# Phase C of a fused transformer kernel: scores of four heads per step in four row tiles, with a new order of the steps

**Profiler page.** The page is one execution under the profiler, slowest core; times in us unless marked ns, Lnnn a source line. Parts: engine busy times, 40 slices in busy tenths (PEclk is TensorE's granted clock), DMA queues, the critical chain, the costliest instruction groups (busy, mean ns, idle before and its releaser), DMA issues.

```text
span 1086.4 us, 24192 instructions
## 1 busy us (share of the span) xinstructions
PE 788.4 (73%) x8244; PEld 469.0 (43%) x8244; DVE 662.1 (61%) x1764; ACT 442.1 (41%) x906; POOL 467.3 (43%) x668
## 2 busy tenths in 40 slices
PE   4368888797979788616887549988888872398860
PEld 2134444444444343313544326766666651155440
DVE  4566898988889984421333335687888664033237
ACT  1005766655666566412333222333233211143326
POOL 6533042736456634434333311155565556333334
PEclk9999999998989899856999866998898885599995
DMA  8786321323141300403999260001110005099938
GB/s 324 140 304 201 90 89 32 117 60 100 42 101 61 71 4 6 166 12 98 344 352 317 89 212 29 29 29 47 41 38 5 6 6 176 22 355 341 327 132 273
DMA packets 112111, 140.91 MB, mean 130 GB/s; under 512 B 20569, under 2 KB 72764, under 8 KB 111760
## 3 DMA queue, kind: packets, MB, share of 16 engines
q1 hardware_dynamic: 103824, 131.50, 38.0%
q0 software_dynamic: 8192, 8.15, 2.5%
HBM read 105.13 MB, written 43.25 MB: 137 GB/s over the span
## 4 chain that ended last, share of the span: by engine, by line
PE 39%; issue 19%; DVE 19%; POOL 8%; DMA 7%; ACT 5%; SPq 1%; POOLq 0%; ACTq 0%; DVEq 0%
PE bank L1435 8%; PE bank L1393 6%; DVE bmax L1179 6%; PE bank L1643 5%; PE bank L1397 4%; PE bank L1479 4%; PE bank L1628 3%; DMA expert_out<-probs,out_row 3%; POOL expert_out L795 3%; POOL bucket L776 3%; DVE xres L1285 2%; PE bank L1593 2%; ACT xn L899 2%; PE bank L1388 2%; ACT kstk L1036 1%
## 5 line engine op out<-in xcount | busy, mean ns | idle before, releaser
L935 ACT ACTIVATE probs<-bank 128x512 f32<-128x512 f32 x320 | 180.9, 594 | 134.5 <-PE bank L1435 133.4
L1179 DVE TENSOR_REDUCE bmax<-bank 128x4 f32<-128x512 f32 x320 | 202.3, 677 | 22.7 <-PE bank L1435 21.4
L776 POOL DMA_INDIRECT bucket<-xn,slot_u x192 | 189.1, 985 | 62.3 <-issue 62.3
L1435 PE MATMUL bank<-qstk,kstk 50*128 50x128 bf16 (+3 forms) x512 | 124.9, 314 | 48.3 <-DVE bmax L1179 33.5
L1435 PE MATMUL bank<-kstk,qstk 48*128 48x512 bf16 (+3 forms) x512 | 122.9, 333 | 32.5 <-DMA kstk<-parts_k 16.4
L746 POOL TENSOR_TENSOR pool_scratch<-minus_half 128x1 bf16<-128x1 f32 x98 | 19.1, 196 | 224.3 <-DVE probs L1266 120.1
L1435 PEld LDWEIGHTS bank<-qstk,kstk 50*128 50x128 bf16 x512 | 36.2, 96 | 143.7 <-DVE bmax L1179 61.8
L1479 PE MATMUL bank<-probs,vext 128*32 128x512 f32 (+3 forms) x1024 | 93.1, 465 | 0.2
L995 ACT ACTIVATE probs<-probs 128x512 f32<-128x512 f32 x64 | 40.3, 630 | 108.1 <-DVE probs L1257 106.9
L1266 DVE TENSOR_TENSOR probs<-bank,probs 128x128 f32<-128x128 f32 x64 | 18.6, 291 | 106.8 <-DMA expert_out<-probs,out_row 93.7
L795 POOL DMA_INDIRECT expert_out<-probs,out_row x64 | 63.4, 991 | 37.4 <-POOL pool_scratch L746 21.7
(11 more groups left out here) (215 smaller groups left out, 1842.6 us busy)
## 6 DMA issues: line engine op xcount, KB each, us to landing
w_own<-L_ffn_w SPq DMA_DIRECT2D x64, 512.0 KB, 5.6
qstk<-L_ffn_w SPq DMA_DIRECT2D x32, 512.0 KB, 5.3
kstk<-L_ffn_w SPq DMA_DIRECT2D x32, 512.0 KB, 5.9
yrows<-expert_out SPq DMA_DIRECT2D x13, 768.0 KB, 4.5
expert_out<-probs SPq DMA_DIRECT2D x9, 768.0 KB, 8.5
qstk<-parts_q SPq DMA_DIRECT2D x32, 192.0 KB, 3.9
kstk<-parts_k SPq DMA_DIRECT2D x32, 192.0 KB, 4.3
bucket<-probs SPq DMA_DIRECT2D x2, 2112.0 KB, 13.6
```

The source lines that it names most:

```text
L776: nc.gpsimd.indirect_dma_start(bucket[:, :], bass.IndirectOffsetOnAxis(ap=slot_u[dp][:, j:j + 1], axis=0), xn2[dp][:, j // K, :], None, bo ...
L935: nc.scalar.activation(probs[:, j, :], SC[:, u % 2, :], ACT.Exp, scale=SCALE) \
L1179: nc.vector.tensor_reduce(bmax[:, at:at + 4], tiles(MX[:, max_bank(k)[0], :]), AX.X, ALU.max) \
L1435: return mm(*operands[n], start=(n == 0), stop=(n == len(operands) - 1), skip_group_check=True)
```

**Starting point.**

- time, median of three runs: 1088.8 us (1083.78 to 1096.89)
- profiled execution: its own time: 1088.24 us
- its span: 1086.4 us
- granted TensorE clock over the span: 0.882
- TensorE busy: 788.4 us (73%)
- VectorE busy: 662.1 us (61%)
- ScalarE busy: 442.1 us (41%)
- GpSimd busy: 467.3 us (43%)

**Task.**

```python
def _L0_attn_b_ref(x, Wqk, bqk, Wv, bv, Wn, bn, Wo, bo):   # B, S, D = 8, 512, 128; 16 heads of 8
    qk = x @ Wqk + bqk
    v = x @ Wv + bv
    n = x @ Wn + bn
    qk = qk.reshape(b, s, 2, NUM_HEADS, HEAD_DIM)
    q, k = (qk[:, :, 0], qk[:, :, 1])
    scores = jnp.einsum('bthd,bshd->bhts', q, k)
    mask = jnp.tril(jnp.ones((s, s), dtype=scores.dtype))
    n_exp = jnp.exp(jnp.transpose(n, (0, 2, 1)))
    attn = scores * mask / n_exp[:, :, :, None]
    ctx = jnp.einsum('bhts,bshd->bthd', attn, v)
    return ctx.reshape(b, s, D_MODEL) @ Wo + bo
...
x = x + _L0_attn_a_ref(_layernorm(x, axis=-1), ...)
x = x + _L0_ffn_ref(_layernorm(x, axis=-1), ...)
x = x + _L0_attn_b_ref(_layernorm(x, axis=-1), ...)
x = x + _L0_ffn_ref(_layernorm(x, axis=-1), ...)
```

**Patch.** The heads are dealt out anew: one group of scores is now four heads that lie in four different 32-row tiles of TensorE, written to all four PSUM banks of scores, where it was two heads in two row tiles and two banks. VectorE masks a group with two instructions. A group's scores wait for both masks of the group before. The groups of the products follow the new dealing, so the columns of the v weights and biases, the rows of Wo and the mask of same heads are laid out anew once, ahead of phase C. Besides, the order of the steps changes: scores at steps 0, 3, 6 and 9, products at 4, 7, 10 and after the last step; VectorE's masks at 0, 4 and 7 and one after the experts are marked, its state step moved to the turn's end, its rows of the experts at 0, 2 and 8; ScalarE's normalisation at step 11 and its evacuations of the products at 7, 9, 12 and the end.

```diff
@@ -98,9 +98,11 @@
            ("wo", 13, 3), ("kr", 15, 0), ("v", 17, 0), ("xt2", 21, 3), ("mt0", 23, 1), ("lg", 26, 3), ("pos", 33, 3))
 C_ORDER = (("ctx", 0, 3), ("n", 1, 1), ("wo", 2, 3), ("q", 3, 1), ("k", 4, 1), ("kt", 6, 1), ("vt", 7, 1),
            ("xt2", 8, 3), ("lg", 10, 3), ("xt", 14, 0), ("pos", 15, 3))
-C_LEAD = 1
 C_UNITS = H // 2
-C_ROWS = (1, 8, 9)
+C_ROWS = (0, 2, 8)
+C_SCORES = (0, 3, 6, 9)
+C_PRODUCTS = (4, 7, 10)
+C_MASKS = (0, 4, 7)
 FINAL_ROWS = 6
 C_ST = 10
 
@@ -451,17 +453,12 @@
         PART_DMAS = len(Q_PARTS)
         BIAS_DMAS = 2 + DH + 4 + 1
         BUCKET_ZERO_DMAS = 2
-        CONST_DMAS = 6
+        CONST_DMAS = 5 + QG
         IDENT_READY, MASKS_READY, ROUTING_READY = 1, 3, 4
         ONES_READY, VAR1_READY, VAR1_REST_READY = 2, 3, 4
         CLEARED_READY = 2
         LN1_READY, SPLIT_EARLY, LN1_REST_READY = 1, 2, 3
-        WEIGHTS_READY, LATE_READY = 1, 2
-
-        def unit_heads(w):
-
-            z, j = divmod(w, QG)
-            return [QG * (2 * z + n) + j for n in range(2)]
+        WEIGHTS_READY, LATE_READY = 1, 3
 
         def masked_pair(w):
 
@@ -489,7 +486,8 @@
             def load_constants():
 
                 for dst, src in ((wq2_s[:, :], Wqk[:, 0:P]), (wkv_s[:, 0:P], Wqk[:, P:2 * P]), (wkv_s[:, P:2 * P], bWv),
-                                 (wo2_s[:, :], bWo), (wn_in[:, :], Wn), (gate_ws[:, :], gate_w)):
+                                 *((wo2_s[32 * j:32 * j + 32, :], bWo.rearrange("(r j d) n -> j r d n", j=QG, d=DH)[j])
+                                   for j in range(QG)), (wn_in[:, :], Wn), (gate_ws[:, :], gate_w)):
                     sp.dma_start(dst, src).then_inc(consts_dma, 16)
 
                 for t in range(2):
@@ -715,9 +713,9 @@
                 link(nc.gpsimd.memset(ones_b[:, :], 1.0))
                 select(keep_k[:, :], [[1, P]], ALU.is_ge, 0.0, cm=-1)
 
-                select(same_head[:, :].rearrange("p (h d) -> p h d", d=DH), [[-DH, H], [0, DH]], ALU.is_ge, 0.0)
-                select(same_head[:, :].rearrange("p (h d) -> p h d", d=DH), [[DH, H], [0, DH]], ALU.is_ge, 0.0,
-                       base=DH - 1, cm=-1)
+                by_slot = same_head[:, :].rearrange("p (j r d) -> p j r d", j=QG, d=DH)
+                select(by_slot, [[-DH, QG], [-QG * DH, GROUPS], [0, DH]], ALU.is_ge, 0.0)
+                select(by_slot, [[DH, QG], [QG * DH, GROUPS], [0, DH]], ALU.is_ge, 0.0, base=DH - 1, cm=-1)
                 select(before[:, :], [[1, P]], ALU.is_gt, 0.0, cm=-1)
                 for t, base in ((sel_o, 0), (sel_d, -DH)):
                     select(t[:, :].rearrange("p (j d) -> p j d", d=DH), [[-32, QG], [-1, DH]], ALU.not_equal, 1.0,
@@ -1000,18 +998,23 @@
             expert_phase(eb)
             load_table(1, ACT.Exp)
 
+            TAKEN = (7, 9, 12)
+
+            def take_heads(c, j):
+
+                take_out(sc_, c * QG + j, c * QG + j + 1, j, (sc_["ctx_full"], c))
+
             def c_body(it, par, on):
                 a, b, c, d = it, it - 1, it - 2, it - 3
                 steps = {u: (name, stage) for name, u, stage in C_ORDER}
                 for u in range(H):
-                    if on[2] and u in (10, 12):
-                        g = (10, 12).index(u)
-                        take_out(sc_, c * GROUPS + g, c * GROUPS + g + 1, g, (sc_["ctx_full"], c))
                     if on[3] and u == 15:
                         gate_exp(rc, d)
                     if on[3] and u == 7:
                         normalise_again(rc, d, 1 - par)
-                    if on[0] and u == 13:
+                    if on[2] and u in TAKEN:
+                        take_heads(c, TAKEN.index(u))
+                    if on[0] and u == 11:
                         act.wait_ge(sc_["factors_ready"], a + 1)
                         wait(act, sc_["xt_full"], a)
                         normalise(xn, a * TB, lambda t: spow[1][:, t:t + 1], lambda t: smean[1][:, t:t + 1]) \
@@ -1031,7 +1034,7 @@
                             .then_inc(sc_["nexp_ready"], 1)
                     if name == "k":
                         act.wait_ge(sc_["proj_full"], b * 5 + 3)
-                        wait(act, sc_["score_full"], (b - 1) * C_UNITS)
+                        wait(act, sc_["score_full"], (b - 1) * QG)
                         for j in range(QG):
                             last = nc.scalar.activation(kz[1 - par][:, j, :], c_bank["k"], ACT.Identity,
                                                         scale=k_keep[:, j:j + 1], bias=k_bias[:, j:j + 1])
@@ -1039,8 +1042,7 @@
                     if name == "xt2":
                         transposed_again(rc, c_bank, d)
                 if on[2]:
-                    for g in (2, 3):
-                        take_out(sc_, c * GROUPS + g, c * GROUPS + g + 1, g, (sc_["ctx_full"], c))
+                    take_heads(c, QG - 1)
 
             act.wait_ge(weights_ready, LATE_READY)
             act.wait_ge(sc_["k_keep_ready"], 1)
@@ -1247,6 +1249,17 @@
             link(ts(row_expert[CAP:P, :], row_expert[CAP:P, :], 1.0, None, ALU.add))
             nc.vector.tensor_copy(wn_s[:, :].rearrange("p (h d) -> p h d", d=DH),
                                   wn_in[:, :].unsqueeze(2).to_broadcast([P, H, DH])).then_inc(weights_ready, 1)
+            natural = den_s[:, 0:2 * P].rearrange("p (t n) -> p t n", t=2)
+            values = [t[:, P:2 * P] for t in (wkv_s, bkv_s)]
+            for n in range(2):
+                last = nc.vector.tensor_copy(natural[:, n, :], values[n])
+            link(last)
+            for n in range(2):
+                for j in range(QG):
+                    last = nc.vector.tensor_copy(
+                        values[n][:, 32 * j:32 * j + 32].rearrange("p (r d) -> p r d", d=DH),
+                        natural[:, n, :].rearrange("p (r j d) -> p j r d", j=QG, d=DH)[:, j, :, :])
+            last.then_inc(weights_ready, 1)
 
             def expert_phase(e):
                 def turn(p, r, par, on):
@@ -1289,42 +1302,22 @@
             dve.wait_ge(sc_["vext_cleared"], 1)
 
             link(nc.vector.tensor_reduce(
-                k_keep[:, :], same_head[:, :].rearrange("p (t j d) -> p j t d", t=GROUPS, d=DH)[:, :, :, 0], AX.X, ALU.add))
+                k_keep[:, :], same_head[:, :].rearrange("p (j r d) -> p j r d", j=QG, d=DH)[:, :, :, 0], AX.X, ALU.add))
             tt(k_bias[:, :], k_keep[:, :], bq_s[:, 1:2].to_broadcast([P, QG]), ALU.mult).then_inc(sc_["k_keep_ready"], 1)
 
-            def mask_scores(c, w):
-                dve.wait_ge(sc_["score_full"], c * C_UNITS + w + 1)
-                wait(dve, sc_["pv_done"], (c - 1) * GROUPS + 2 * (w // QG) + 2)
-                at = 2 * (w % 2)
-                tt(masked_pair(w).rearrange("p b (t n) -> p (b t) n", n=P),
-                   SC[:, at:at + 2, :].rearrange("p b (t n) -> p (b t) n", n=P),
-                   keep_k[:, :].unsqueeze(1).to_broadcast([P, 2 * TB, P]), ALU.mult).then_inc(sc_["probs_ready"], 1)
+            def mask_scores(c, j):
+                dve.wait_ge(sc_["score_full"], c * QG + j + 1)
+                wait(dve, sc_["pv_done"], (c - 1) * QG + j + 1)
+                for z in range(2):
+                    tt(masked_pair(QG * z + j).rearrange("p b (t n) -> p (b t) n", n=P),
+                       SC[:, 2 * z:2 * z + 2, :].rearrange("p b (t n) -> p (b t) n", n=P),
+                       keep_k[:, :].unsqueeze(1).to_broadcast([P, 2 * TB, P]), ALU.mult).then_inc(sc_["probs_ready"], 1)
 
             def c_body(it, par, on):
                 a, b, c, d = it, it - 1, it - 2, it - 3
 
                 reads = {u + 1: name for name, u, _ in C_ORDER}
                 for u in range(H):
-                    if on[2] and u % 2 == 0:
-                        mask_scores(c, u // 2)
-                    if on[1] and reads.get(u) == "q":
-                        dve.wait_ge(sc_["proj_full"], b * 5 + 2)
-                        dve.wait_ge(sc_["nexp_ready"], b + 1)
-                        wait(dve, sc_["ctx_full"], b - 1)
-                        stt(qs[1 - par], c_bank["q"], bq_s[:, 0:1], nexp[:, :], ALU.add, ALU.mult) \
-                            .then_inc(sc_["q_ready"], 1)
-                    if on[3] and reads.get(u) == "wo":
-                        dve.wait_ge(sc_["wo_full"], d + 1)
-                        dve.wait_ge(sc_["bias_added"], d + 1)
-                        xt = xres[:, bass.ds(d * TB, TB), :]
-                        tt(xt, tiles(c_bank["wo"]), xt, ALU.add).then_inc(sc_["residual_ready"], 1)
-                        dve.wait_ge(sc_["residual_ready"], d + 1)
-                        statistics(0, rc, d * TB, d).then_inc(rc["var_ready"], 1)
-                    if on[1] and reads.get(u) == "kt":
-                        dve.wait_ge(sc_["proj_full"], b * 5 + 4)
-                        wait(dve, sc_["state_full"], b)
-                        tt(kn[:, :, :], tiles(c_bank["kt"]), bkv_s[:, 0:P].unsqueeze(1).to_broadcast([P, TB, P]),
-                           ALU.add).then_inc(sc_["kn_ready"], 1)
```

(73 more changed lines are left out.)

**Forecast.** VectorE was to bound phase C: 23.4 us busy, 4 us gaps and about 1 us for the banks make a turn 28.5 to 29 us, 2.5 us less; eight turns give 1088.8 - 20 = 1069 us, range 1050 to 1090.

**After the run.** The kernel now needs 2.7% less time.

| | before | after |
|---|---|---|
| time, median of four runs each | 1089.57 us (1083.78 to 1096.89) | 1059.45 us (1055.13 to 1063.01) |
| ratio, 95% interval | | 0.9729 (0.9682 to 0.9776) |
| profiled execution: its own time | 1088.24 us | 1060.32 us |
| its span | 1086.4 us | 1058.6 us |
| granted clock over the span | 0.882 | 0.843 |

Some executions of every kernel take over 1.5% longer than its fastest; the ratios in this document leave them out, the medians don't. The change makes the kernel 30 us faster. Run again beside the kernel before in a later session it took 1057.32 us, at a ratio of 0.970 (0.9622 to 0.9778).

A forecast was written before the change was run, and what follows sets the result against it.

The forecast's parts named there:

- Four row tiles would make a group of four heads cost what two cost: TensorE's scores in phase C: four heads in about 1.1 us, 4.5 us a turn instead of 9.3, 4.8 us less.
- VectorE would then set the turn: Phase C: with TensorE's scores shorter and the masks unchanged at 9.8 us a turn, VectorE bounds it at about 27.5 us.
- VectorE's own time: VectorE's busy time in a full turn of phase C, put at 23.4 us from 29.87 busy of 40 us.
- 4 us for gaps: Small gaps between VectorE's dependent instructions in a turn of phase C, estimated at 4 us.
- the sum, 28.5 us: Length of a full turn of phase C after the change, forecast at 28.5 to 29 us, 2.5 us less.
- VectorE's wait for the positions: VectorE's idle 3.54 us at a turn's end in phase C, behind TensorE's last products; it should go.
- the single set of score banks: Phase C: the third group's scores can't start before the second group's masks end, about 1 us of VectorE idle time.
- eight turns at 2.5 us each: Phase C, on the path throughout: eight turns carry scores, each 2.5 us shorter, so 20 us come off the end.
- The positions ahead of the last products: TensorE's order at a turn's end in phase C: positions first, so VectorE's wait of 3.54 us should go.
- The rival, a less busy TensorE that is granted a lower clock: Phase C: scores and products in hand-offs at half speed, a 33 us turn, kernel 1102 us; slower by over 1%: 0.13.
- The rearranged weights: Weights copied once into the new layout, costing under 2 us.

**Why the prediction was right, and what it mis-sized.**

The measured time, 1059.45 us, is 2.7% below the 1089.57 us before (ratio 0.9729, interval 0.9682 to 0.9776). The main cause is that the scores of four heads run in four row tiles at once: by its ratio, a kernel with the tiles alone and the old order of steps was 25 us faster than before (13 to 37), and its phase C (the attention without softmax, 307.3 us before and 275.1 us after) was 19.4 of those 32.2 us shorter. The new order of steps took off the other 12.8 us; by itself, with the scores issued for two tiles at a time, it took off 6.4 us. The prediction had forecast 1069 us.

- Four row tiles would make a group of four heads cost what two cost. Right: 1.17 us for four heads, 1.16 us for two before. With a group issued for two tiles and then two it took 1.72 us, and with that alone phase C went from 275.1 back to 300.9 us. The Trainium skill (TensorE: Matmul & The Clock Gate, "Measured speedup vs the span model") has 3.07 times for four row tiles over one, with 512 columns; no run here shows one tile. Four against two tiles were measured, a factor of 1.8 to 1.9 (two pairs in succession took 2.05 to 2.21 us at the full clock before).
- VectorE would then set the turn. Right: it is busy 104.70 of 111.38 us in four full turns, where it was 102.43 of 123.45. The Trainium skill (TensorEngine Tiling (Array Packing), "PSUM Bottleneck") says that tiling speeds up TensorE and not the reading of PSUM, which may become the limit; the trace agrees, as the eight masks still take 1.22 us each.
- VectorE's own time was put at 23.4 us a turn, from two windows of 20 us, plus 4 us for gaps. Mis-sized in both terms: over whole turns it is 25.6 us before and 26.2 us after, and all its idle time after is 1.7 us a turn. The busy time was 2.8 us too small and the idle time (the gaps and 1 us for the banks) 3.3 us too large, so it was luck that the sum, 28.5 us, came near the 27.8 us of a turn.
- VectorE's wait for the positions (each token's place at its expert, which TensorE counts) would go, and the single set of score banks would cost about 1 us. Right: the wait, 2.5 us a turn in the mean before (9.9 us in four), is gone, and VectorE waits 0.6 us a turn for scores.
- The step that made the sum too small is that eight turns at 2.5 us each come off. Four full turns gave 11.8 us, near 3 us each, but the three turns ahead of them gave 13.7 us, and from them to the last slots came 6.7 us. Of the 13.7 us, 8.8 us lie in one turn, the third, in which the pipeline still fills and the first scores are made. Its window, from one projection for n to the next, before and then after, and one unchanged projection in it each:

```profile
655.11:687.35 32.24, 29.63 (x304) 21.26 (x303) 17.37 (x38) 8.10 (x14) 2.78 (x5) 0.72 0.08 26
...
659.13 2.08 PE L1393 MATMUL bank<-xnT,wq_s 128*128 128x512 f32 x2
```

```profile
653.51:676.98 23.47, 19.16 (x306) 13.73 (x303) 17.96 (x36) 7.88 (x14) 2.78 (x5) 0.92 0.12 35
...
657.16 1.13 PE L1409 MATMUL bank<-xnT,wq_s 128*128 128x512 f32 x2
```

Before, TensorE was busy for 29.6 of 32.2 us there while VectorE was busy for 17.4: this turn was bound by TensorE, its granted clock was 0.72, and part of the scores ran at 1.2 GHz, where a pair of heads takes 2.08 us. After, TensorE was back at 2.4 GHz near the turn's start: the projections for n, q, k and v, which the change leaves alone in TensorE's work, took 5.6 us in it, where they took 9.4 us. So of the 10.5 us that TensorE was less busy in this turn, 3.8 us are the clock in these rows alone and not shorter scores; why the clock rose earlier stays open. With the tiles alone this turn took 30.0 us and with the order at two tiles 27.7 us; with both, 23.5 us. The prediction took every turn for a full one, and reckoned with no help from the clock.

- The positions ahead of the last products were taken for a gain in themselves. That held only together with the last masks' new place behind the marking of the experts. Moved alone in the kernel before, they cost 2.6% (phase C 343.7 against 307.3 us), as TensorE idled 3.57 us for the experts in front of products that were ready, and its clock fell to 0.81. Moved alone in the kernel with four tiles and the old order, they made phase C 313.1 us, where it was 287.9. With the whole change but the products put back ahead of the positions, phase C was 14.4 us longer than with the full change, though by the ratios of the times only 3 us are left of that, within their intervals.
- The rival, a less busy TensorE that is granted a lower clock, didn't come: TensorE was busy 80% of the four full turns after and 86% before, and the clock was 0.91 and 0.92. The two rows that it was read from didn't stand for the rest: in the same trace, at 16.62 busy us of 20, from 700 to 720 us, the clock was 1.00. Nor did the clock of the full turns follow the busy share over the other kernels: 0.83 with two tiles at a time (busy 88%), 0.81 with the positions moved alone (83%), 0.93 with four tiles in the old order (78%), and 0.86 with the positions moved in that one (74%).
- The rearranged weights would cost under 2 us. Nothing speaks against it: VectorE's ten copies all lie between 484.5 and 486 us of the span, far ahead of phase C, and phase C began 0.3 and 1.1 us later than before in the two traces.

Not settled: what the state step at the turn's end, the rows' places and the normalisation between the evacuations are worth each; they were never moved alone. And the timed runs don't separate the four tiles in the old order (0.9659 to 0.9878) from the whole change (0.9682 to 0.9776): the 12.8 us between them rest on one trace of the former and two of the latter. Phase C of the kernel before rests on one trace too, with a granted clock of 0.882 over the span, where its executions in the two later sessions had 0.82 to 0.87. And the new order was never run with the old pairs of heads and both sets of score banks, so what it gives by itself is known only from the kernel with two tiles at a time.

**What to carry to other kernels.**

When two engines hand work back and forth, order both queues alike: moving one consumer ahead on TensorE paid only once VectorE also made its input first, and cost 2.6 and 2.9% in the two kernels where it didn't. Read busy times over a whole turn of the pipeline, and the filling turns separately, as another engine may bound them, at another clock. Where matmuls use 32 rows of the array, try to deal them so that four neighbours lie in four row tiles, even if this takes all the banks that were double buffers: here that cost VectorE 0.6 us of waiting a turn and took 4.3 us of TensorE's work away.

**What the runs showed of the hardware beyond the expected.**

Issued for two row tiles and then for the other two, sixteen score matmuls took 1.72 us at the full clock and 3.11 us at half. Two pairs on the same two row tiles in succession took 2.05 to 2.21 us in the kernel before, four tiles in turn 1.17 us. So two pairs in succession overlap somewhat more if they lie in different row tiles: 1.72 against 2.05 us at the least. The ends of matmuls are modelled in the profile, so the size of this difference is uncertain.

The last products of a full turn often ran at half clock, behind TensorE's waits at the turn's end. In the changed kernel they did in all four full turns, 0.43 us a record against 0.28, behind a wait of up to 1.7 us for the masks. In the kernel before, the last two groups did in the turns that end at 743.61, 775.01 and 835.80 us (1.94 us for a group against 1.08), and in the turn between, which ends at 804.62 us, neither did. With four tiles in the old order they did in one turn of four, where TensorE's longest wait for the masks was 1.2 us. What decides it isn't shown.
